# Trial operations ahead of the first gather pass of a four-part graph network kernel

**Profile.** One profiled execution on the slowest core, in us unless ns is written; L12 is line 12 of the kernel. 1 busy time (PEld: TensorE's weight loads), 2 busy tenths in 40 slices (PEclk: granted clock), 3 DMA queues, 4 the chain that ended last, 5 costly groups with the idle time before them and its releaser, 6 DMA issues.

```text
span 18427.0 us, 291422 instructions
## 1 busy us (share of the span) xinstructions
PE 11123.5 (60%) x49252; PEld 6894.6 (37%) x49252; DVE 11403.0 (62%) x30228; ACT 3472.8 (19%) x6607; POOL 13447.6 (73%) x13379
## 2 busy tenths in 40 slices
PE   5555444444444445666666666555555555899998
PEld 3222222222322223444444444222222222677776
DVE  4444455555555556666666665666665555788888
ACT  0000100000100002222222222222233333122222
POOL 5777677777677775777767776777767777577776
PEclk9999965555555556666666666666656666899999
DMA  2111111111111111222222222111111111566654
GB/s 47 26 26 26 28 24 24 24 24 23 27 24 24 24 24 50 59 60 60 60 65 60 59 60 51 33 33 33 33 34 33 33 33 33 124 153 152 152 153 125
DMA packets 951972, 983.41 MB, mean 53 GB/s; under 512 B 562443, under 2 KB 603531, under 8 KB 951916
## 3 DMA queue, kind: packets, MB, share of 16 engines
q0 software_dynamic: 425984, 600.64, 15.5%
q1 hardware_dynamic: 525932, 382.15, 7.9%
HBM read 884.60 MB, written 97.15 MB: 53 GB/s over the span
## 4 chain that ended last, share of the span: by engine, by line
PE 54%; DVE 19%; issue 18%; DVEq 7%; ACT 1%; DMA 1%; SPq 0%; POOL 0%; POOLq 0%; ACTq 0%
PE psum L1254 29%; DVE wide L954 8%; DVE ring L892 5%; DVEq L905 4%; PE psum L1291 4%; PE psum L1343 4%; PE psum L1294 3%; PE psum L1369 2%; PE psum L1358 2%; DVE stage L994 2%; DVE agg L902 2%; PE psum L1301 2%; PE psum L1407 1%; PE psum L1214 1%; DVEq L902 1%
## 5 line engine op out<-in xcount | busy, mean ns | idle before, releaser
L502 POOL DMA_INDIRECT ring<-table,idx x13312 | 13399.2, 1007 | 4479.4 <-issue 3329.4
L1254 PE MATMUL psum<-ring 128*64 128x128 f32 (+1 forms) x23296 | 6514.3, 413 | 6904.4 <-DVE ring L892 5073.0
L1254 PEld LDWEIGHTS psum<-ring 128*64 128x64 f32 (+1 forms) x23296 | 3975.0, 224 | 10183.9 <-issue 6482.8
L902 DVE TENSOR_TENSOR agg<-psum,agg 64x128 f32 (+1 forms) x13312 | 3797.5, 285 | 5467.2 <-PE psum L1254 5112.8
L892 DVE TENSOR_SCALAR ring<-iota,dst_l,weight 128x128 f32<-128x128 f32 x9984 | 3377.0, 356 | 911.1 <-issue 911.0
L551 ACT COPY idx<-src_i 128x4 int32 (+1 forms) x2916 | 563.3, 193 | 9889.0 <-PE psum L1254 9882.3
L954 DVE RECIPROCAL wide<-wide 128x512 f32<-128x512 f32 x416 | 1392.3, 3347 | 7.3
L1291 PE MATMUL psum<-wide,mlp 6*128 6x512 f32 (+1 forms) x832 | 845.8, 1119 | 0.0
L616 ACT ACTIVATE wide<-psum,centred 128x512 f32<-128x512 f32 x416 | 285.8, 687 | 2082.5 <-PE psum L1291 2082.5
L1294 PE MATMUL psum<-wide,blk 128*128 128x512 f32 x832 | 649.9, 875 | 0.0
L892 DVE TENSOR_SCALAR ring<-iota,dst_l 128x128 f32<-128x128 f32 x1664 | 465.9, 293 | 150.4 <-issue 150.4
(11 more groups left out here) (185 smaller groups left out, 9038.0 us busy)
## 6 DMA issues: line engine op xcount, KB each, us to landing
ring<-table,idx POOLq DMA_INDIRECT x13312
wide<-in_dst_rows SPq DMA_DIRECT2D x208, 512.0 KB
edge_d<-wide SPq DMA_DIRECT2D x208, 256.0 KB
wide<-w_table SPq DMA_DIRECT2D x1664, 32.0 KB
wide<-edge_d SPq DMA_DIRECT2D x208, 256.0 KB
wide<-mask_d SPq DMA_DIRECT2D x416, 128.0 KB
table<-stage SPq DMA_DIRECT2D x42, 448.0 KB, 3.0
table<-stage SPq DMA_DIRECT2D x70, 224.0 KB, 2.4
```

Source lines behind the costliest of these rows:

```text
L502: pool.indirect_dma_start(gathered[:, k, 0:PASS_WIDTH[q]], None, table, bass.IndirectOffsetOnAxis(ap=idx[:, k:k + 1], axis=0))\
L902: dve.tensor_tensor(to, (window3[k % 2] if q == 7 else window[k % 4])[0:w], to, ALU.add).then_inc(added, 1)
L1254: pe.matmul(window[k % 4][0:w], gathered[:, k, 0:w], onehot[:, k % 4, :], start=True, stop=True)\
```

**Timings so far.**

| what | value |
|---|---|
| median of 3 runs | 18420.34 us (18417.81 to 18421.16) |
| span of the profiled execution | 18427.0 us |
| GpSimd (POOL) busy | 13447.6 us (73%), 13379 instructions |
| VectorE (DVE) busy | 11403.0 us (62%) |
| TensorE (PE) busy | 11123.5 us (60%) |
| ScalarE (ACT) busy | 3472.8 us (19%) |
| indirect gathers (L502) | 13312, 1007 ns mean |

**Computes.**

```python
h = jnp.maximum(_layernorm(x, axis=-1), 0.0)
# block L0, three layers
xw = h @ W[i]
msg = edge_weight[:, None] * xw[edge_src]
agg = jax.ops.segment_sum(msg, edge_dst, num_segments=n) + b[i]
h = jnp.where(agg >= 0, agg, prelu_a[i] * agg)
...
x = x + _L0_gnn_ref(h, src, dst, edge_weight, ...)
```

**Patch.** Ahead of GpSimd's clears and of the first gather, GpSimd makes two small index tiles and then issues ten groups of eight indirect gathers from the input `x` (128, 127, 126, 124, 122, 120, 112, 96, 64 and 32 rows), eight indirect scatters of one element in each of 128 rows, and eight such scatters that add. It waits for every group to land before the next. SyncE gets 16 single-row loads at addresses from registers, VectorE 48 copies of a single column at an address from a register, TensorE 48 matmuls with one such column. Nothing that the rest of the kernel reads is written.

```diff
@@ -39,6 +39,7 @@
 BN_PARTS = N_NODES // BN_PART
 EPS = 1e-5
 BIG = 1e30
+TRIAL_ROWS = (128, 127, 126, 124, 122, 120, 112, 96, 64, 32)
 assert BLOCKS == STEPS * SB and STEPS % 2 == 0 and N_NODES % BN_PART == 0 and N_EDGES < EDGES
 
 assert UNIT <= 512 and UNIT * len(EDGE_PASSES) * (TURNS // 2) == HALF
@@ -142,6 +143,7 @@
         w1_table = dram("w1_table", [NW, 64])
         edge_d = dram("edge_d", [P, HALF])
         mask_d = dram("mask_d", [2, HALF])
+        trial_d = dram("trial_d", [16384, 1])
 
 
         agg = sb("agg", [P, NW])
@@ -184,6 +186,8 @@
         blk = sb("blk", [P, P])
         hist_i = sb("hist_i", [P, 2, K], I32)
         end_a = sb("end_a", [P, 1], I32)
+        trial_i = sb("trial_i", [P, 8], I32)
+        trial_c = sb("trial_c", [1, 16], I32)
 
         gathered = ring[:, 0:K * P].rearrange("p (k w) -> p k w", k=K)
         onehot = ring[:, K * P:2560].rearrange("p (k w) -> p k w", k=4)
@@ -319,6 +323,13 @@
         fix_pe = sem("fix_pe")
         fix_act = sem("fix_act")
         out_stored = sem("out_stored")
+        trial_made = sem("trial_made")
+        trial_rows = sem("trial_rows")
+        trial_put = sem("trial_put")
+        trial_added = sem("trial_added")
+        trial_one = sem("trial_one")
+        trial_mm = sem("trial_mm")
+        trial_copied = sem("trial_copied")
 
         N_LOADS = 21
         IN3 = GROUP + 4
@@ -372,6 +383,13 @@
                     sp.dma_start(mask_in[n][s * D:(s + 1) * D, :], a["dst_rows"][s:s + 1, n:n + HALF]
                                  .rearrange("o (r c) -> (o r) c", c=CHUNKS)).then_inc(mask_loaded, 16)
             assert len(small_loads) == N_LOADS
+            sp.wait_ge(trial_made, 2)
+            at = nc.values_load_multi_w_load_instructions(
+                trial_c[0:1, 0:16], engines=[mybir.EngineType.SP], min_val=0, max_val=15,
+                skip_runtime_bounds_check_because="numbers 0 to 15")[1]
+            for k in range(16):
+                sp.dma_start(wide[k:k + 1, 8600:8664], a["x"][bass.ds(at[k], 1), :]).then_inc(trial_one, 16)
+            sp.wait_ge(trial_one, 16 * 16)
 
             sp.wait_ge(dve_setup, 1)
             sp.dma_start(mlp[0:3, 0, 0:64], mlp_d[0:3, 0, :]).then_inc(moved, 16)
@@ -487,6 +505,24 @@
             own.link(pool.affine_select(ident[:], ident[:], [[-1, P]], ALU.not_equal, 1.0, base=0, channel_multiplier=1))
             pool.memset(zeros_b[:], 0.0).then_inc(consts, 1)
             pool.memset(zero_rows[:], 0.0).then_inc(consts, 1)
+            pool.iota(trial_i[:], [[1, 8]], base=0, channel_multiplier=97).then_inc(trial_made, 1)
+            pool.iota(trial_c[:], [[1, 16]], base=0, channel_multiplier=0).then_inc(trial_made, 1)
+            pool.wait_ge(trial_made, 2)
+            for g, n in enumerate(TRIAL_ROWS):
+                for k in range(8):
+                    pool.indirect_dma_start(wide[0:n, 8000 + 64 * k:8064 + 64 * k], None, a["x"],
+                                            bass.IndirectOffsetOnAxis(ap=trial_i[0:n, k:k + 1], axis=0))\
+                        .then_inc(trial_rows, 16)
+                pool.wait_ge(trial_rows, 16 * 8 * (g + 1))
+            pool.wait_ge(consts, 4)
+            for k in range(8):
+                pool.indirect_dma_start(trial_d, bass.IndirectOffsetOnAxis(ap=trial_i[:, k:k + 1], axis=0),
+                                        zero_rows[:, k:k + 1], None).then_inc(trial_put, 16)
+            pool.wait_ge(trial_put, 16 * 8)
+            for k in range(8):
+                pool.indirect_dma_start(trial_d, bass.IndirectOffsetOnAxis(ap=trial_i[:, k:k + 1], axis=0),
+                                        zero_rows[:, k:k + 1], None, compute_op=ALU.add).then_inc(trial_added, 16)
+            pool.wait_ge(trial_added, 16 * 8)
 
             pool.wait_ge(dve_setup, 2)
             pool.memset(agg[:, NP:NW], 0.0).then_inc(zero_done, 1)
@@ -964,6 +1000,15 @@
                 dve.wait_ge(e_stored, 16 * EDGE_TURN0(q) // 2)
 
             link(dve.memset(small[:, 0:1], EPS))
+            dve.wait_ge(trial_made, 2)
+            at = nc.values_load_multi_w_load_instructions(
+                trial_c[0:1, 0:16], engines=[mybir.EngineType.DVE], min_val=0, max_val=15,
+                skip_runtime_bounds_check_because="numbers 0 to 15")[1]
+            dve.wait_ge(consts, 4)
+            for k in range(48):
+                last = dve.tensor_copy(wide[0:64, 8700 + k:8701 + k], ident[0:64, bass.ds(at[k % 16], 1)])
+            last.then_inc(trial_copied, 1)
+            dve.wait_ge(trial_copied, 1)
             dve.wait_ge(x_loaded, 16)
             for i in own.turns(STEPS, 1):
                 norm_stats(i)
@@ -1178,6 +1223,15 @@
             pe.wait_ge(consts, 4)
             pe.wait_ge(dve_setup, 1)
 
+            pe.wait_ge(trial_made, 2)
+            at = nc.values_load_multi_w_load_instructions(
+                trial_c[0:1, 0:16], engines=[mybir.EngineType.PE], min_val=0, max_val=15,
+                skip_runtime_bounds_check_because="numbers 0 to 15")[1]
+            for k in range(48):
+                last = pe.matmul(psum[0:64, 7, k:k + 1], zeros_b[:, 0:64], zeros_b[:, bass.ds(at[k % 16], 1)],
+                                 start=True, stop=True)
+            last.then_inc(trial_mm, 1)
+            pe.wait_ge(trial_mm, 1)
             pe.matmul(setup_ps[:, 0:2], blk[:], mlp_b[:, :, 0], start=True, stop=True).then_inc(pe_setup, 1)
             pe.wait_ge(dve_setup, 3)
             pe.wait_ge(pads_done, 16)
```

**Estimate beforehand.** GpSimd was taken to bound the first pass: twelve groups (139 us) end at about 141 us, clears (13 us) reach 155, additions of 5 and 4 us put the first gather at 164 us, 40 us late; predicted 18460 us, range 18440 to 18525.

**Effect.** Run time stayed within half a per cent, up by 0.45%.

The changed kernel takes 18502.7 us (median of 3 runs, 18499.97 to 18504.39), 82.4 us more than before: ratio 1.0045, 95% interval 1.003 to 1.006. The forecast was slower, 18460 us, with a range of 18440 to 18525 us.

A forecast was written before the change was run, and what follows sets the result against it.

The forecast's parts named there:

- the trial at 148 us: GpSimd before the clears: twelve groups of 11.6 us (139 us), plus 5 us for uneven rows and 4 us for loads and adding scatters.
- 5 us for uneven row counts: Trial groups of 127, 124 or 122 rows: dealt to one, four or two DMA engines, they land later, about 5 us over these groups.
- 4 us for the input loads and the adding scatters: GpSimd's trial: early loads sharing the queues, and the scatters that add, together cost 4 us.
- a late start of the first pass moves the end by as much: First pass, paced by GpSimd at 1.255 us a gather: nothing behind has slack, so the first gather's delay moves the end equally.
- the other engines' work is hidden: Set-up: work on SyncE, VectorE and TensorE lengthens it by perhaps 10 us, hidden behind GpSimd.
- the plain groups: GpSimd's trial: a group of eight gathers takes 9.7 us, plus 1.6 us landing and 0.3 us issue, 11.6 us.
- The clears: GpSimd after the trial: 14 clears no longer hide in the node stage, at 0.84 us and a small gap, 13 us.
- that rival: Groups of 127, 124, 122 rows: descriptors for few engines made one after another, tens of us more, near 18520 us; chance one in five.
- the 164 us forecast: Start of the first pass's first gather, after trial, clears and two additions: 164 us, 40 us late.
- The way to no change: GpSimd's trial gathers: descriptor time falls in proportion to rows, giving back up to 15 us; time 18445 us, within 0.2%.

**Why the prediction was right in its direction and 43 us short.**

**The main cause.** GpSimd's queue is in order, and the trial's 96 indirect transfers hold it until 194 us, so the first gather of the first pass starts at 205.4 us instead of 124.0 us. Those 81.4 us are the measured loss of 82.4 us. The forecast counted this wait too, but put the trial at 148 us (twelve groups of 11.6 us, 5 us for uneven row counts, 4 us for the input loads and the adding scatters); it took 191.4 us, and the difference is the 43 us by which the forecast fell short. With GpSimd's trial transfers left out and everything else kept, the kernel took 18433.0 us, where the kernel before takes 18429.0 us on the same chip; with only GpSimd's transfers kept it took 83.3 us more than before.

**Right: a late start of the first pass moves the end by as much.** The prediction read the first pass as bound by GpSimd, one gather per 1.255 us, with nothing behind it that takes a late start back. In the trace after, the pass has 1653 gathers in 2080 us, as before. Over five variants the first gather came 2.0, 50.1, 61.2, 79.2 and 81.1 us late, and the kernel took 4.0, 52.5, 64.6, 84.3 and 83.3 us longer: one for one, within about 5 us. The two profiled executions agree less well: their spans, 18502.1 and 18427.0 us, differ by 75.1 us; the profiled execution of the kernel before was slower than the three that were timed (18417.8 to 18421.2 us).

**Right: the other engines' work is hidden; its size came out by luck.** It was put at 10 us of set-up behind GpSimd. In the trace after, TensorE's first transposes start 10.2 us late (61.76 against 51.60 us) and the last table copy is issued at 130.0 us, 75 us before the first gather. But only 2.0 us of that lateness stays when GpSimd's transfers are left out, and with GpSimd's transfers alone the transposes start at 60.86 us, 9.3 us late: what made the 10 us was GpSimd's transfers beside the loads, not the other engines' work.

**Right: the plain groups.** A group was put at 11.6 us (eight gathers at 1.25 us, landing 1.6 us, issue 0.3 us). With 128 rows in all uneven groups, those clear of the input loads took 11.8 to 12.4 us. The clears took 11.4 us where 13 were counted.

**The step that failed: 5 us for uneven row counts.** The prediction counted only the later landing of rows that lie on few DMA engines. That is there and small: away from the loads the group of 127 rows waited 4.1 us to land and that of 122 rows 2.9 to 3.3 us, where that of 126 waited 1.7 us. But the runs show that the descriptors themselves take longer: 0.94 us for 128 rows, 0.98 for 126 and 120, 1.0 for 121, but 1.28 for 124, 1.66 for 122 and 2.54 for 127. In the group of 127 rows there is also a pause of 15.5 us before the eighth gather, and the group takes 41.7 us in all instead of 11.6 us. With 121 rows there, the pause went and the first gather came 20.3 us earlier; with 128 rows in all five uneven groups it came 31.3 us earlier, and the kernel's loss fell from 82.4 to 52.5 us. So the term was about 31 us, not 5: some 23 us of longer descriptors and 17 us of pauses, less what the groups would else have waited for their rows beside the loads. The prediction had named the descriptors, as made one after another for few engines, but gave this one chance in five. Its price, tens of us for the groups of 127, 124 and 122 rows, fits: they took 40 us more than three plain ones. The result lies in the range because the range reached to that rival's 18520 us, not because the sum had the step right.

The Trainium skill, page "DMA: Bandwidth & Descriptors", section "Why a DMA increments its semaphore by 16 and not by 1", says that the rows are dealt to the largest number of engines, up to 16, that divides their count, and that 127 partitions go to a single engine. By that, 127, 122, 124 and 121 rows put 127, 61, 31 and 11 rows on each engine they use, and 128 rows put 8. The trace agrees in the time of the descriptors: the two ends, 0.94 and 2.54 us, make 0.0134 us for each further row on an engine, from which 61, 31 and 11 rows would take 1.65, 1.25 and 0.98 us, against the 1.66, 1.28 and 1.0 us measured.

The sizes of the packets on the software DMA queue show the same shares, a row being 256 bytes. The eight gathers of 126 rows left 112 packets of 2304 bytes, 14 shares of 9 rows for each gather; those of 121 rows left 88 of 2816 bytes, 11 shares of 11 rows; a gather of 127 rows left seven packets of 4096 bytes and one of 3840, one share of 127 rows. The traces do not name the engine that moved a packet.

**Also mis-sized: 4 us for the loads and the adding scatters together.** With 128 rows in the uneven groups, the three groups beside the input loads took 17.1, 14.8 and 17.8 us, 14.9 us more than three plain ones, most of it waiting to land (7.2, 5.2 and 8.1 us where the later groups of 128 rows waited about 2 us). The adding scatters took 1.56 us each where the plain ones took 0.96 us, which made their group 4.5 us longer than a plain one. With the 31 us above these make some 51 us where 9 were counted; less the quicker clears, that is, to about 1 us, the 41 us by which the first gather came later than the 164 us forecast.

**The way to no change did not happen.** The thought was that descriptor time falls in proportion to rows, which would give back 15 us. (The ten groups have 1051 rows and not the 1031 of that sum, so it would have been 13 us.) A gather of 32 rows still took 0.86 us, against 0.94 us for 128: a quarter of the rows saves less than a tenth of the time.

**Still open.** What the pause inside the group of 127 rows waits for. Moved to the end of the gathers, long after the loads, the group still took 30.7 us and paused for 4.5 us, so the pause is 11 us shorter away from the loads but does not go. Moving it did not help the kernel either (84.3 us above before): the groups that took its place beside the loads grew by almost as much as it shrank. Shorter pauses of 2.3 to 2.7 us stand in groups of 120 or 112 rows behind the uneven ones.

Where the pauses stand can be counted, which is not yet a cause. Take for each gather the rows of one of its shares and one more (128 for 127 rows, 9 for 128), add up, and begin anew with the gather that follows a pause. In every case the pause stands where this sum reaches 1024: with the uneven groups it goes from 968 to 1096 at the 16th gather and from 1023 to 1032 at the 48th, with 121 rows from 1018 to 1027 at the 43rd, and with the group of 127 rows last from 1016 to 1024 at the 46th and from 912 to 1040 at the 79th. With 128 rows in the uneven groups the ten groups add up to 616, and no pause was seen. But the gathers of the first pass add 9 each, and of its first 800, after the very first, none waits more than 0.31 us, so the count alone does not make a pause. No run tests it.

**What to carry to other kernels.**

An engine that looks idle at the start of a kernel has only as much room as there is before the first thing that its in-order queue must deliver; put the price of added work against that moment, not against the engine's busy share. Price an indirect transfer by how its row count divides into shares, not by its rows: padding 127 rows to 128 makes descriptors 2.7 times quicker here (2.54 against 0.94 us), and cutting 128 rows to 32 saves almost nothing.

**What the runs showed of the hardware.**

Descriptors for an indirect transfer on GpSimd have a nearly fixed price of 0.86 to 0.94 us for 32, 64, 96, 112 and 128 rows, and the time rises with the rows of one share to 2.54 us for 127; scattering one element of each row costs the same (0.96 us) as gathering 64; adding in the transfer takes it to 1.56 us. The wait for a group to land is short away from the input loads (1.4 to 2.5 us for groups that are spread over 14 to 16 shares) and 5 to 8 us beside them, for groups of 121, 124, 126 and 128 rows alike. A gather dealt in fewer than 16 shares leaves short packets besides, one set for each share short of 16, with 4 bytes for each row of a share: 15 sets of 508 bytes for 127 rows, two of 36 bytes for 126.
